# A gated delta-rule block between two expert layers: key norms moved into per-token coefficients, key products put on VectorE, and new instruction orders

### What does this kernel compute?

```python
K = K / (jnp.linalg.norm(K, axis=-1, keepdims=True) + 1e-06)
Q = Q / (jnp.linalg.norm(Q, axis=-1, keepdims=True) + 1e-06)
def step(S, inp):
    ct, st, kt, vt, bt = inp
    S0, S1 = (S[:, :, 0], S[:, :, 1])
    Sd = jnp.stack([ct[..., None] * S0 + st[..., None] * S1, -st[..., None] * S0 + ct[..., None] * S1], axis=2)
    pred = jnp.einsum('bhsd,bhd->bhs', Sd, kt)
    Sn = Sd + bt[:, :, None, None] * (vt - pred)[..., None] * kt[:, :, None, :]
    return (Sn, Sn)
retrieved = jnp.einsum('blhsd,blhd->blhs', Y, Q) * sel_C_gate[..., None]
...
x = x + 0.5 * _L0_ffn_ref(_layernorm(x, axis=-1), ...)
x = x + _L0_attn_ref(_layernorm(x, axis=-1), ...)
x = x + 0.5 * _L0_ffn_ref(_layernorm(x, axis=-1), ...)
```

### What does the change do?

The in-block products are made from keys that are not divided by their norms. The inverse norms go through a transpose of their own (job "norm") and are multiplied into the coefficients of att_band, and into lane3[:, 1], bp and tail, from which the scaled keys are made. keys() of GpSimd is gone; scaled() and sums() are calls of VectorE now. The diagonal of qd, once copied by ScalarE, is a product on VectorE. The lists of all engines and PLAN have a new order.

```diff
-                act.wait_ge(pq_ready, NPAIR * (t + 1))
-                nc.scalar.activation(qd[:].rearrange("p n i j -> p n (i j)")[:, :, 0::BLK + 1],
-                                     pq[:, BAT["q0"][0]:BAT["q0"][1]].rearrange("p (n i) -> p n i", i=BLK), ACT.Copy).then_inc(qd0_ready, 1)
+                act.wait_ge(mL_ready, t + 1)
+                job_full(act, "norm", t)
+                nc.scalar.activation(mL[:, 2], bank("norm", t)[:, 0:P], ACT.Copy).then_inc(rk_ready, 1)
...
+                nc.tensor.transpose(job("norm", t)[:, 0:P], n2[:].rearrange("p i n -> p (i n)"), ident).then_inc(m_full, 1)
...
-                        pe.wait_ge(kn_ready, s + 2)
+                        pe.wait_ge(kv_ready, B * (s + 2))
```

GpSimd loses, and VectorE gets (the same operations on V, and kv in place of kn):

```diff
-            def keys(m):
-
-                pool.wait_ge(kv_ready, B * (m + 1))
-                pool.wait_ge(ninv_ready, m + 1)
-                nc.gpsimd.tensor_tensor(kn.rearrange("p b (h d) -> p b h d", d=HD), kv[:, :, 0:DI].rearrange("p b (h d) -> p b h d", d=HD),
...
+            def sums(m):
+
+                dve.wait_ge(xa_ready, B * (m + 1))
+                dve.wait_ge(st_res, 16 * (m + 1))
+                V.tensor_tensor(rs[:], acc[:], xa[:], ALU.add).then_inc(res_ready, 1)
+
+            def scaled(m, by, dst, rdy, wait):
+                dve.wait_ge(kv_ready, B * (m + 1))
+                dve.wait_ge(wait, m + 1)
+                V.tensor_tensor(dst[:, :, 0], kn.rearrange("p b (h d) -> p b h d", d=HD),
+                                        by[:].rearrange("p (b h) -> p b h", b=B).unsqueeze(3).broadcast_to([P, B, H, HD]),
+                                        ALU.mult).then_inc(rdy, 1)
```

att_loss, att_inputs and att_band:

```diff
-                V.scalar_tensor_tensor(bh(bp[:]), lane3[:, 3, :, 0], -1.0, bh(sg[:, 5]), ALU.mult, ALU.mult).then_inc(bp_ready, 1)
+                chm.add(V.scalar_tensor_tensor(lane3[:, 1, :, 0], bh(sg[:, 5]), -1.0, bh(ninv[:, 0]), ALU.mult, ALU.mult))
+                chm.link(V.scalar_tensor_tensor(lane3[:, 1, :, 1], bh(sg[:, 5]), -1.0, bh(ninv[:, 0]), ALU.mult, ALU.mult))
+                V.tensor_tensor(bh(bp[:]), lane3[:, 3, :, 0], lane3[:, 1, :, 0], ALU.mult).then_inc(bp_ready, 1)
+                V.tensor_tensor(tail[:], tail[:], ninv[:, 0], ALU.mult).then_inc(tail_ready, 1)
+                chm.add(V.tensor_copy(n2[:].rearrange("p i n -> p (i n)").rearrange("p (b s h) -> p b s h", b=B, s=2),
+                                      bh(ninv[:, 0]).unsqueeze(2).broadcast_to([P, B, 2, H])))
...
-                for s in range(2):
-                    chm.add(V.tensor_scalar(lane3[:, 1, :, s], bh(sg[:, 5]), -1.0, None, ALU.mult))
...
-                ch.add(V.tensor_tensor(dn1[:], m4[:, :, 1:], nb4[:, :, 1:], ALU.mult))
-                ch.add(V.tensor_tensor(diag(qq, 1), band("q1"), m4[:, :, 1:], ALU.mult))
-                ch.link(V.tensor_tensor(d2[:], m4[:, :, 2:], m4[:, :, 1:3], ALU.mult))
-                ch.add(V.tensor_tensor(diag(dd, 1), band("k1"), dn1[:], ALU.mult))
+                ch.link(V.tensor_tensor(dn1[:], m4[:, :, 1:], r4[:, :, 0:3], ALU.mult))
+                ch.add(V.tensor_tensor(diag(qq, 0), band("q0"), r4, ALU.mult))
+                ch.add(V.tensor_tensor(diag(qq, 1), band("q1"), dn1[:], ALU.mult))
+                ch.link(V.tensor_tensor(d2[:], m4[:, :, 2:], dn1[:, :, 0:2], ALU.mult))
+                ch.add(V.tensor_tensor(dn1[:], dn1[:], nb4[:, :, 1:], ALU.mult))
```

TensorE's list around the last scan (that of the groups before changes in the same way):

```diff
             dots_of(2, 0, 3)
             lanes_of(3, "gr", gk, gk_ready, 8)
+            dots_of(2, 1, 3)
             warm_scan(3)
             pe.wait_ge(r_ready, 3)
             nc.tensor.transpose(job("rT", 3)[:, 0:P], rL[:].rearrange("p 5 i -> p (5 i)"), ident).then_inc(m_full, 1)
-            dots_of(2, 1, 3)
             lanes(3)
-            lanes_of(3, "qt", qs, qs_ready, 8)
             out_of(2, 0)
             lanes_of(3, "xm", xk, xk_ready, 8)
+            out_of(2, 1)
+            lanes_of(3, "qt", qs, qs_ready, 8)
             pe.wait_ge(ret_ready, 3)
             nc.tensor.transpose(job("retT", 3)[:, 0:P], ret[:].rearrange("p 5 3 -> p (5 3)"), ident).then_inc(m_full, 1)
-            out_of(2, 1)
-            out_of(3, 0)
-            out_of(3, 1)
             warm_scan(4)
             pe.wait_ge(r_ready, 4)
             nc.tensor.transpose(job("rT", 4)[:, 0:P], rL[:].rearrange("p 6 i -> p (6 i)"), ident).then_inc(m_full, 1)
+            out_of(3, 0)
+            out_of(3, 1)
             pe.wait_ge(ret_ready, 4)
```

VectorE's list over the last two groups, in part:

```diff
-            att_read(2, 0)
-            att_bands(3, 0)
-            att_read(2, 1)
-            att_bands(3, 1)
-            att_inputs(3)
-            att_frame(3)
+            att_bands(3, 0)
+            scaled(3, bp, gk, gk_ready, bp_ready)
+            out_back(1)
+            att_inputs(3)
+            att_bands(3, 1)
+            att_read(2, 0)
+            att_frame(3)
+            att_read(2, 1)
+            scaled(3, tail, xk, xk_ready, tail_ready)
             out_turn(2)
...
+            att_read(3, 0)
             segment(3, 6)
-            att_read(3, 0)
-            out_back(2)
             segment(3, 7)
             att_read(3, 1)
+            out_back(2)
             out_turn(3)
```

More of the change, by code:

```diff
@@ L765, in _ @@
             weights_T(-2)
-            for q in range(0, 13):
+            for q in range(0, 26):
                 chunk(0, q)
             turned_x(-2)
-            for q in range(13, 32):
+            for q in range(26, 32):
                 chunk(0, q)
-            chunk(1, 0)
             table(LOGEXP)
             router(1)
-            for q in range(1, 7):
+            for q in range(0, 7):
                 chunk(1, q)
@@ L784, in _ @@
             branch_in(-1)
+            for q in range(9, 11):
+                chunk(1, q)
+            keys(-1, 0)
+            keys(-1, 1)
+            chunk(1, 11)
             table(SILU)
@@ L787, in _ @@
             gate(-1)
-            chunk(1, 9)
+            chunk(1, 12)
+            queries(-1, 0)
+            chunk(1, 13)
+            queries(-1, 1)
+            chunk(1, 14)
+            keys(-1, 2)
+            keys(-1, 3)
+            for q in range(15, 17):
+                chunk(1, q)
             gates(-1)
-            chunk(1, 10)
-            queries(-1, 0)
-            queries(-1, 1)
-            chunk(1, 11)
             table(LOGEXP)
             norms(-1)
-            for q in range(12, 17):
+            for q in range(17, 19):
+                chunk(1, q)
+            turned(-1, "q", qTt)
+            for q in range(19, 23):
                 chunk(1, q)
             magnitude(-1)
-            for q in range(17, 22):
-                chunk(1, q)
-            turned(-1, "q", qTt)
-            turned(-1, "k", kTt)
+            chunk(1, 23)
             turned_x(-1)
-            for q in range(22, 24):
+            for q in range(24, 28):
                 chunk(1, q)
             decays(-1)
-            for q in range(24, 26):
+            for q in range(28, 30):
                 chunk(1, q)
+            turned(-1, "k", kTt)
+            chunk(1, 30)
+            doubled(-1, gk, gk_ready)
+            chunk(1, 31)
             drive(-1)
-            for q in range(26, 31):
-                chunk(1, q)
             turning(-1)
-            chunk(1, 31)
+            doubled(-1, xk, xk_ready)
             dots_out(-1, 0)
@@ L816, in _ @@
             router(2)
-            doubled(-1, gk, gk_ready)
-            doubled(-1, xk, xk_ready)
-            lanes_g(0)
-            for q in range(0, 3):
+            chunk(2, 0)
+            lanes(0)
+            for q in range(1, 4):
                 chunk(2, q)
             dots_out(-1, 1)
-            lanes(0)
+            lanes_g(0)
+            lanes_x(0)
             xnorm(0)
-            lanes_x(0)
-            for q in range(3, 6):
-                chunk(2, q)
-            branch_in(0)
-            for q in range(6, 8):
-                chunk(2, q)
-            weights_T(0)
-            for q in range(8, 10):
-                chunk(2, q)
-            keys(0, 0)
-            keys(0, 1)
-            keys(0, 2)
-            keys(0, 3)
+            chunk(2, 4)
+            lanes_q(0)
+            chunk(2, 5)
+            weights_T(0)
+            chunk(2, 6)
+            branch_in(0)
+            for q in range(7, 9):
+                chunk(2, q)
             table(SILU)
@@ L840, in _ @@
             gate(0)
-            chunk(2, 10)
-            starts(0, 0)
-            gates(0)
+            for q in range(9, 11):
+                chunk(2, q)
+            queries(0, 0)
+            queries(0, 1)
+            keys(0, 0)
+            keys(0, 1)
             for q in range(11, 13):
                 chunk(2, q)
-            lanes_q(0)
+            keys(0, 2)
+            keys(0, 3)
             chunk(2, 13)
-            queries(0, 0)
-            queries(0, 1)
-            for q in range(14, 16):
-                chunk(2, q)
+            gates(0)
@@ L869, in _ @@
-            for q in range(28, 32):
+            for q in range(15, 18):
+                chunk(2, q)
```

(378 more changed lines are left out.)

268 lines of the change are left out of this document (113 added, 155 removed), and 52 rows, old and new, of the table PLAN.

### Where does the old version spend its time?

How to read it: one execution, slowest core, us unless ns; L and a number is a source line. 1 busy time by engine, 2 the same in 40 slices (tenths; PEclk the granted TensorE clock), 3 DMA queues, 4 the chain that set the end, 5 groups by cost and what they waited for, 6 DMA issues and landing times.

```text
span 801.4 us, 11231 instructions
## 1 busy us (share of the span) xinstructions
PE 687.1 (86%) x4022; PEld 553.9 (69%) x4022; DVE 465.2 (58%) x1631; ACT 391.3 (49%) x667; POOL 83.2 (10%) x113
## 2 busy tenths in 40 slices
PE   2999999999998889998884590096899999999997
PEld 2899768876787666875553250043699999999997
DVE  4122227498888888998986978823343433342421
ACT  1554658785486745685524450001343453543542
POOL 2237200120010300003100200000000000000000
PEclk9999999999999989999857696597899999999999
DMA  6120010000100001000000010000100200200000
GB/s 191 46 70 6 1 40 14 1 1 0 54 1 1 1 1 40 1 1 0 1 27 0 14 40 0 0 0 1 40 1 1 54 1 1 53 1 1 14 1 14
DMA packets 17766, 14.76 MB, mean 18 GB/s; under 512 B 1384, under 2 KB 14384, under 8 KB 17712
## 3 DMA queue, kind: packets, MB, share of 16 engines
q1 hardware_dynamic: 17712, 14.05, 6.0%
HBM read 9.86 MB, written 4.19 MB: 18 GB/s over the span
## 4 chain that ended last, share of the span: by engine, by line
PE 41%; DVE 13%; issue 1%; ACT 1%; POOL 0%; DVEq 0%
PE y_ps L1080 16%; PE h_ps L1067 4%; PE h_ps L1035 4%; PE h_ps L1037 4%; PE h_ps L1036 4%; DVE pr L1826 2%; DVE pr L1828 1%; DVE X L1829 1%; DVE cb L1827 1%; DVE G L1817 1%; PE m_ps L1249 1%; DVE prod L1815 1%; PE m_ps L1221 1%; PE m_ps L1230 1%; PE m_ps L1067 1%
## 5 line engine op out<-in xcount | busy, mean ns | idle before, releaser
L1080 PEld LDWEIGHTS y_ps<-w,hb 128*128 128x128 f32 x2048 | 268.3, 194 | 29.2 <-ACT hb L578 4.7
L1080 PE MATMUL y_ps<-w,hb 128*128 128x128 f32 x2048 | 270.9, 277 | 5.8 <-DVE acc L1621 3.1
L578 ACT ACTIVATE hb<-h_ps,cols 128x512 f32<-128x512 f32 x256 | 170.3, 686 | 168.5 <-PE h_ps L1037 167.8
L1621 DVE SCALAR_TENSOR_TENSOR acc<-y_ps,comb,acc 128x128 f32<-128x128 f32 x240 | 67.4, 344 | 120.9 <-PE y_ps L1080 119.8
L1035 PE MATMUL h_ps<-xh,w1h 128*128 128x512 f32 x256 | 126.1, 492 | 0.1
L1037 PE MATMUL h_ps<-xl,w1h 128*128 128x512 f32 x256 | 103.6, 405 | 0.0
L1036 PE MATMUL h_ps<-xh,w1l 128*128 128x512 f32 x256 | 103.3, 403 | 0.0
L547 ACT ACT_TABLE_LOAD x58 | 74.4, 1283 | 1.8 <-PEq L2221 0.8
L1037 PEld LDWEIGHTS h_ps<-xl,w1h 128*128 128x128 f32 x256 | 49.6, 194 | 11.9
L1035 PEld LDWEIGHTS h_ps<-xh,w1h 128*128 128x128 f32 x256 | 50.4, 197 | 7.7 <-ACT hb L578 3.6
L1036 PEld LDWEIGHTS h_ps<-xh,w1l 128*128 128x128 f32 x256 | 50.6, 198 | 1.4 <-issue 0.5
(11 more groups left out here) (308 smaller groups left out, 903.0 us busy)
## 6 DMA issues: line engine op xcount, KB each, us to landing
w1s<-in_w SPq DMA_DIRECT2D x8, 256.0 KB, 2.7
gated<-zt SPq DMA_DIRECT2D x4, 512.0 KB, 3.5
gk<-gated SPq DMA_DIRECT2D x4, 512.0 KB, 4.6
xin<-in_x SPq DMA_DIRECT2D x4, 256.0 KB, 3.1
residual<-rs SPq DMA_DIRECT2D x4, 256.0 KB, 2.3
rs<-residual SPq DMA_DIRECT2D x4, 256.0 KB, 4.8
out_x<-xr SPq DMA_DIRECT2D x4, 256.0 KB, 2.4
win<-in_win SPq DMA_DIRECT2D x1, 400.0 KB, 3.4
```

The costliest lines, as they stand in the source:

```text
L578: nc.scalar.activation(hb[:, q % HBUF, :], hbank(n, q)[:], ACT.Gelu, bias=col("b1", q)).then_inc(gelu_done, 1)
L1080: ins = nc.tensor.matmul(yps[e % YBANKS][:, b * D:(b + 1) * D], hb[:, q % HBUF, b * P:(b + 1) * P], w2[:, e, hc, :], start=(hc == 0 and b ...
L1621: ins = V.scalar_tensor_tensor(dst[:, b, :], yps[e % YBANKS][:, b * D:(b + 1) * D], comb[:, b, e:e + 1], acc[:, b, :], ALU.mult, ALU.add)
```

### How long did it take before?

| | before |
|---|---|
| time, median of 3 runs | 797.91 us (792.69 to 798.76) |
| the profiled execution | 803.21 us, span 801.4 us |
| TensorE busy | 687.1 us (86%) |
| VectorE busy | 465.2 us (58%) |
| ScalarE busy | 391.3 us (49%) |
| GpSimd busy | 83.2 us (10%) |
| mean granted TensorE clock | 0.929 |

### Did it help?

New time over old: 0.9562, so faster.

The kernel takes 761.08 us (757.85 to 763.11) against 795.6 us (792.69 to 798.76) for the kernel before on the same chip: the ratio is 0.9562, with a 95% interval of 0.95 to 0.9623. That is 34.5 us. The profiled execution took 757.85 us, with a span of 756.0 us against 801.4, so the two traces are 45.4 us apart, more than the medians. The profiled execution of before is longer than all of its timed runs, and that of after is its shortest run, so the traces overstate the gain.

What follows compares the result with a forecast made beforehand. TensorE, 91% busy, was taken to bound the kernel up to 395 us, and VectorE from there to 519 us. The sum 797.9 - 16.5 - 7 - 2.5 gave about 772 us, range 760 to 785.

Steps and rivals of the forecast that it cites:

- 16.5 us for it: After the last scan: keep-warm matmuls and rT transpose ahead of out_of(3) remove a 19.8 us wait, give back about 3.
- 0.87 us for each keep-warm matmul: Last scan: the 28 matmuls, 0.87 us each, run beside the scan, whose blocks take about 1.1 us.
- In the first 395 us only VectorE's small gain and the new order act: 2.5 us: Start to 395 us: gain of 2.5 us, uncertain by several, from VectorE's small gain and the new order.
- TensorE was 91% busy in these 395 us: Up to 395 us the experts' matmuls keep TensorE 91% busy; from there to 519 us VectorE sets the end.
- that is 7 us: Last two time blocks: 5 us of VectorE's idle time removed, with the blocks' VectorE work 7 us gained.
- the 5.2 us of idle time ahead of the norms: VectorE's idle time ahead of the norms; of it and the 4.0 us for mL, 5 us were counted as gain.
- VectorE's wait of 4.0 us for the copied coefficients (mL): VectorE's idle time for mL; of it and 5.2 us ahead of the norms, 5 us were counted as gain.
- VectorE gains little, 1 us per block: Each block: stretching beside GpSimd's products, 4.9 us in all, goes, but VectorE takes on their work; gain 1 us.
- Turning the keys no longer waits for the norms: Last two blocks: freed keys, with frame and retT copy changes, save 5 us of VectorE idling, within the 7 us.
- the three terms: 16.5 us after the last scan, 7 us in the last two blocks, 2.5 us in the first 395 us.
- The strongest way to the other side: First four groups: TensorE starves for y banks, 8 us or more each, ending near 805 us; slower by over 1%: 0.02.

Runs made afterwards that it cites:

- the first four experiments: Last scan's order alone in kernel before, 778.24 us; undone in kernel after, 779.7; products and sum back on GpSimd, 762.38; old orders in kernel after, 792.09.

### Why was the prediction right, and which of its terms were not?

**The main cause.** The forecast was 772 us (760 to 785), the measured time is 761.08, just inside. The largest single cause is an order of TensorE's queue: 28 matmuls whose results nobody reads stood behind two output matmul groups that waited 37 us for a VectorE copy (retT). When the wait ended, the scan that they should accompany was nearly over, and they ran for 24.4 us ahead of the one transpose (rT) that VectorE needed. With them and the transpose ahead of the output matmuls, and nothing else changed, the kernel took 778.24 us against 799.04; with that order and the place of the retT copy undone in the new kernel it took 779.7 us, where the new kernel by its ratio would stand at 764; and with the 28 matmuls simply left out of the old kernel it took 781.22 us against 799.34. The forecast had 16.5 us for it (19.8 us of wait less about 3 given back). The traces give 17.5 and 16.9, the times 20.6 and 14.9.

One detail of that step came out otherwise. The forecast took 0.87 us for each keep-warm matmul. Beside the scan the 28 keep TensorE busy for 32.4 us, about one scan step each, and its granted clock is 0.82 there. They still end 2 us before the transpose, so this costs nothing, but they do not hold the clock at its full level either.

**The step that was mis-sized: "In the first 395 us only VectorE's small gain and the new order act: 2.5 us".** From the second token group to the solve of the third time block the trace is 306.6 us long before and 295.3 after, 11.3 us. With the old orders and the new arithmetic and engines it is 305.4 us, so nearly all of it is the new order. The other traces bear it out: 305.5 and 305.0 us in two more kernels with the old order there, 296.9, 296.9 and 298.5 us in three more with the new one.

The busy time of the stages shows where it comes from. The columns are the stage and its length, then busy us of PE, PEld, DVE, ACT, POOL, then PEclk. The two stages run from the second group to the start of the fourth, and from there to the third solve. With the old orders and the new arithmetic:

```profile
70.66:257.67 187.01, 178.30 (x1089) 143.15 (x1087) 128.67 (x462) 128.18 (x231) 9.18 (x18) 1.00 0.04 12
257.67:376.07 118.40, 106.97 (x608) 81.22 (x608) 105.02 (x381) 76.25 (x138) 6.60 (x12) 0.97 0.03 8
```

and after:

```profile
70.69:256.34 185.65, 180.22 (x1101) 145.28 (x1101) 133.39 (x476) 130.23 (x233) 8.85 (x18) 1.00 0.04 12
256.34:366.02 109.68, 104.61 (x618) 80.24 (x617) 99.71 (x367) 75.52 (x138) 5.93 (x12) 1.00 0.03 8
```

VectorE's work over both stages is the same, 233.7 and 233.1 us. The new order does 4.7 us more of it in the first stage, where TensorE is busy 95 to 97% of the time and VectorE had time left, and 5.3 us less in the second, where both engines are nearly full (VectorE 89 to 91%, TensorE 90 to 95%). One such move can be read in the lists: the second half of the block products, att_bands(1, 1), stood behind the split of the fourth group and stands ahead of it now. The second stage is 8.7 us shorter: TensorE has 2.4 us less to do there and idles 5.1 us instead of 11.4. What it waited for is in the list of its waits in the second stage, with the old orders:

```profile
PE m_ps L1059 <- DVE rT L1839: 2.4, 1, 2.4
PE m_ps L1066 <- DVE rs L1632: 1.8, 1, 1.8
...
PE h_ps L998 <- DVE xl L1550: 1.3, 1, 1.3
```

and after:

```profile
PE m_ps L1190 <- DVE angr L1744: 0.9, 1, 0.9
...
PE m_ps L1146 <- DVE rs L1644: 0.5, 1, 0.5
```

With the smaller rows its waits for results of VectorE are 6.9 us with the old orders and 1.4 us after. VectorE did not set the pace of this stage alone: with the old orders the chain that ended last runs through TensorE for 60.1 of the 68.6 us before the solve of the third block. That the moved VectorE work is what shortened TensorE's waits fits these rows, but no run moved it alone, and which moves of calls give how much was not tried.

I had read that TensorE was 91% busy in these 395 us and took it for the limit of all of them. Cut by stage, the trace of before has VectorE as busy as TensorE from 262 us on (106.8 and 108.3 of 119.9 us), with 11.7 us of idle time of TensorE to be had:

```profile
261.76:381.66 119.90, 108.25 (x618) 82.11 (x617) 106.75 (x373) 78.24 (x141) 15.63 (x17) 0.97 0.02 8
```

**The last two blocks: "that is 7 us".** From the solve of the third block to the rT copy after the last scan it takes 142.3 us in the kernel in which only the last scan's order is new, and 134.7 in the kernel after: 7.6 us, as the forecast had it. Against the trace of the kernel before, with the 18.2 us of the last scan's order taken off, it is 12.7 us: that trace holds 5 us more ahead of the norms of the last block's keys, in a stretch with a low clock of TensorE (last section). The forecast counted part of them, since the 5.2 us of idle time ahead of the norms are among those it took 5 from. VectorE's wait of 4.0 us for the copied coefficients (mL) is gone.

**"VectorE gains little, 1 us per block" from the work off GpSimd.** Right, and it may be less. GpSimd's 128x1024 product takes 1.93 us; an instruction or group of VectorE that starts beside it is stretched by 1.2 to 1.8 us; VectorE's own product takes 1.22 us. With the products and the sum put back on GpSimd the new kernel took 762.38 us, ratio 0.9536 against 0.9562. The page "SBUF — State Buffer" of the Trainium skill, section "SBUF: two separate sides", says that GpSimd and some instructions of VectorE, such as those with two inputs in SBUF, share a pair of ports as an exclusive lock and not by splitting the bandwidth: whoever starts first has the pair for the whole instruction. The stretched rows agree in kind: with the products on GpSimd, an instruction that started with 1.38 us of GpSimd's product left took 1.23 us more, and a group that started with 2.34 us left took 1.73 us more, somewhat less than a wait to the product's end would be.

**"Turning the keys no longer waits for the norms", counted with the 7 us.** Little of it was used. In the last block ScalarE copied the turned queries only behind the logarithm and the arctangent of the rates, so the keys were turned at 417.1 us, only 4 us ahead of the reciprocal of the norms at 421.1 us. With the keys of the last block made to wait for the norms again, the stretch from the norms to the rT copy grew by 4.4 us, 2.4 of them came back behind it, and the time was 762.79 us, ratio 0.9551 against 0.9562: no difference that the runs can tell.

**The whole.** All of the new arithmetic and the moved operations with the old orders take 792.09 us against 799.04, 7 us less; the other 28 are orders. By the traces the three terms are 17, 7.6 and 11.3 us, 36 in all, where the forecast had 26 and the ratios of the times give 35; what lifted the result to the edge of the range is the last of them. The strongest way to the other side, TensorE starving in the first four groups behind the added VectorE calls, did not come: its waits for VectorE to empty the y banks, 3.1 us in all over the first 395 us before, no longer stand in the list of its waits there.

### What carries over to other kernels?

Matmuls that only keep TensorE warm stand in its queue like any others. Look at where they ran and not where they were meant to run: behind one late operand they become a block of work on the critical path, here 24 us, and leaving them out cost nothing that the traces could show. And before giving an engine's busy share as the limit of a stage, cut the stage until the busy shares stop changing, and read what the limiting engine waits for in each piece. Here 5 us of VectorE's work went from a piece in which both engines were nearly full to one in which VectorE had time left, and the whole stretch became some 10 us shorter.

### What did the runs show that I had not expected?

Five us of difference between traces of kernels whose orders are the same up to there go with TensorE's clock in the projections of the last block. The timeline of before, and then that of the kernel with only the last scan's order new, at the same instructions (the z projection behind the retT copy, and a group of gate matmuls):

```profile
404.43 2.08 PE L1119 MATMUL m_ps<-xnT,win 128*128 128x512 f32 x2 [2.84 <-DVE retT L1868]
...
410.41 1.20 PE L1147 MATMUL m_ps<-gw,xc 128*128 128x112 f32 x4
```

```profile
399.64 1.12 PE L1119 MATMUL m_ps<-xnT,win 128*128 128x512 f32 x2 [0.58 <-DVE retT L1868]
...
402.96 0.70 PE L1147 MATMUL m_ps<-gw,xc 128*128 128x112 f32 x4
```

Where TensorE waited 2.84 us for the copy, the same matmuls ran at the lower of its two levels, 1.2 GHz (mean granted clock of the stretch 0.74), and where it waited 0.58 us most ran at 2.4 GHz (0.87); the stretch is 45.7 and 40.6 us long. The kernel without the last keep-warm matmuls waited 2.85 us and was slow in the same way, the one with the old orders and new arithmetic waited 1.00 us and was not (0.91), which is where its 6.0 us stand, most of the 7 that it gained. This goes together in four traces; that the wait causes the low clock was not tried. The page "TensorE: Matmul & The Clock Gate" of the Trainium skill, section "What's actually happening", has a gate that is at half rate by default and is opened by activity, which would fit. In the new order the copy stands behind these projections, and the stretch is 36.4 us long at a granted clock of 0.91.

These 5 us are probably in the measured gain too. The seven runs of the kernel before that stood beside the first four experiments had mean granted clocks of 0.928 to 0.932 over the whole kernel and took 798.33 to 800.72 us; its trace has 0.929. One other run of it had 0.938, and took 795.7 us. No trace of these runs was kept, so where they lost the clock is not shown.
